# Cross-attention megakernel: ones filled in two parts, values projected between keys, first keys loaded by groups, mask summed ahead of the loop

## The diff under test

GpSimd fills the rows of ones of the first head's ring half ahead of the layer norm and those of the other half behind it. SyncE reads back each group of key chunks (3, 3, 3 and 4) as soon as its own chunks are stored, with the next group's stores issued first. TensorE projects a chunk of values behind each chunk of keys, and ScalarE moves each to `v_all` at once. The mask is read by ScalarE's own DMA queue into `spare`, a part of `big`, and summed behind the projections and before the exponentials; SyncE no longer reads it there.

```diff
         mask_stage = [flat3(probs)[:, n * MCH * TQ // 4:(n + 1) * MCH * TQ // 4].bitcast(U8) for n in range(2)]
-        mask_junk = flat3(probs)[:, 3 * TQ:3 * TQ + MCH * TQ // 4].bitcast(BF16)
...
+        sum_stage = [spare[:, n * MCH * TQ // 4:(n + 1) * MCH * TQ // 4].bitcast(U8) for n in range(2)]
+        sum_junk = spare[:, 2 * MCH * TQ // 4:3 * MCH * TQ // 4].bitcast(BF16)
         gate_t = spare[0:E, KST * PARTS * HALF:KST * PARTS * HALF + TQ]
...
-        RING_SET = 4 + 2 * KRING, 6 + 2 * KRING
+        RING_SET, ONES_SET = 2 + 2 * KRING, (2, 4, 6)
...
-            def store_k(l):
-                for c in range(NCH):
+            def store_k(l, c0=0, c1=NCH):
+                for c in range(c0, c1):
                     sp.wait_ge(sem(f"k_split{l}"), c + 1)
...
-            def check_mask():
-                for c in range(NFULL // MCH):
-                    if c > 1:
-                        sp.wait_ge(sem("mask_summed"), c - 1)
-                    sp.dma_start(mask_stage[c % 2].rearrange("p (t q) -> p t q", q=TQ),
-                                 a["mask_t"][c * MCH * P:(c + 1) * MCH * P, :].rearrange("(t p) q -> p t q", p=P)
...
-            def ready(l, what):
+            def ready(l, what, c1=NCH):
...
                     for n in range(KST):
-                        sp.wait_ge(sem(f"k_stored{l}_{n}"), 16 * len(range(n, NCH, KST)))
-
-            def load_first(l):
-
-                sp.wait_ge(sem("ring_set"), RING_SET[l])
-                ready(l, "k")
-                if l:
...
-                    for g in range(len(K_GROUPS)):
-                        load_keys(l, 0, g)
-                    store_q(l)
-                ready(l, "q")
-                load_queries(l, 0)
-                if l == 0:
-                    for g in range(len(K_GROUPS)):
-                        load_keys(l, 0, g)
-                load_queries(l, 1)
+                        sp.wait_ge(sem(f"k_stored{l}_{n}"), 16 * len(range(n, c1, KST)))
+
+            def load_first0():
+
+                for g, (c0, c1) in enumerate(K_GROUPS):
+                    if g == 0:
+                        store_k(0, 0, c1)
+                        sp.wait_ge(sem("ring_set"), RING_SET)
+                        ready(0, "q")
+                        load_queries(0, 0)
+                    if g + 1 < len(K_GROUPS):
+                        store_k(0, *K_GROUPS[g + 1])
+                    ready(0, "k", c1)
+                    load_keys(0, 0, g)
+                load_queries(0, 1)
                 for g in range(len(K_GROUPS)):
-                    load_keys(l, 1, g)
-                load_queries(l, 2)
+                    load_keys(0, 1, g)
+                load_queries(0, 2)
+
...
+            def load_first1():
+                ...
...
             sp.dma_start(x_sb[:, :, :], a["x"].rearrange("(t p) c -> p t c", p=P)).then_inc(sem("x_in"), 16)
             setup()
             store_q(0)
-            store_k(0)
-            load_first(0)
-            check_mask()
+            load_first0()
             load_heads(0)
             store_k(1)
             sp.wait_ge(sem("v_proj1"), NCH)
...
+            chain, ones_set = [0], [0]
 
             def link(ins):
                 chain[0] += 1
                 ins.then_inc(sem("pool_chain"), 1)
                 pool.wait_ge(sem("pool_chain"), chain[0])
 
-            def set_ring(l):
-
-                wide = E * TQ if l else KRING * KW
-                if l:
-                    pool.wait_ge(sem("gated0"), 2 * E * 4)
-                cleared = []
-                if l == 0:
-                    cleared += [k_ring[row:row + 32, off + TK:off + KW] for row in (0, HB) for off in range(0, KRING * KW, KW)]
-                    cleared += [q_ring[row:row + 32, :] for row in (KR, HB + KR)]
+            def set_ones(l, c0, c1):
+
+                for row in (KR, HB + KR):
+                    ones_set[0] += 1
+                    nc.gpsimd.memset(k_ring[row:row + 32, c0:c1].bitcast(F32), 1.0).then_inc(sem("ones_set"), 1)
+                    pool.wait_ge(sem("ones_set"), ones_set[0])
+
+            def set_ring():
+
+                cleared = [k_ring[row:row + 32, off + TK:off + KW] for row in (0, HB) for off in range(0, KRING * KW, KW)]
+                cleared += [q_ring[row:row + 32, :] for row in (KR, HB + KR)]
                 for n, part in enumerate(cleared):
                     nc.gpsimd.memset(part.bitcast(F32), 0.0).then_inc(sem("ring_set"), 1)
                     pool.wait_ge(sem("ring_set"), n + 1)
-                for n, row in enumerate((KR, HB + KR)):
-                    nc.gpsimd.memset(k_ring[row:row + 32, 0:wide].bitcast(F32), 1.0).then_inc(sem("ring_set"), 1)
-                    pool.wait_ge(sem("ring_set"), RING_SET[l] - 1 + n)
 
             def constants():
                 link(nc.gpsimd.memset(ident_f[:, :], 0.0))
                 nc.gpsimd.affine_select(out=ident_f[:, :], in_=ident_f[:, :], compare_op=ALU.not_equal, fill=1.0,
                                         base=0, pattern=[[-1, P]], channel_multiplier=1).then_inc(sem("ident"), 1)
                 pool.wait_ge(sem("ident"), 1)
-                set_ring(0)
+                set_ring()
+                set_ones(0, 0, KW)
                 for e in range(E):
                     nc.gpsimd.memset(rank[:, e:e + 1], float(E - e)).then_inc(sem("rank"), 1)
                 nc.gpsimd.memset(ones_f[:, :], 1.0).then_inc(sem("rank"), 1)
...
                 pool.wait_ge(sem("rank"), E + 4)
 
             constants()
-            set_ring(1)
+            pool.wait_ge(sem("xn_q0"), QT)
+            set_ones(0, KW, 2 * KW)
+            pool.wait_ge(sem("gated0"), 2 * E * 4)
+            set_ones(1, 0, E * TQ)
 
 
         @block.scalar
         def _(act):
             A = nc.scalar.activation
-
-            def project_k():
-                for c in range(NCH):
-                    w = chunk_w[c]
-                    act.wait_ge(sem("k_proj0"), c + 1)
-                    if c >= KST:
-                        act.wait_ge(sem(f"k_stored0_{c % KST}"), 16 * (c // KST))
-                    A(k_st[0][:, c % KST, 0, 0:w], ps[:, c % 2, 0:w], ACT.Identity, bias=b_col[:, 0, 1:2]).then_inc(sem("k_evac0"), 1)
 
             def set_v(c):
 
+            def project_kv():
+                for c in range(NCH):
+                    w = chunk_w[c]
+                    act.wait_ge(sem("k_proj0"), c + 1)
+                    if c >= KST:
+                        act.wait_ge(sem(f"k_stored0_{c % KST}"), 16 * (c // KST))
+                    A(k_st[0][:, c % KST, 0, 0:w], ps[:, c % 2, 0:w], ACT.Identity, bias=b_col[:, 0, 1:2]).then_inc(sem("k_evac0"), 1)
+                    set_v(c)
+
             def std_of(tag):
+            def load_mask(c):
+
+                if c > 1:
+                    act.wait_ge(sem("mask_summed"), c - 1)
+                if c < NFULL // MCH:
+                    act.dma_start(sum_stage[c % 2].rearrange("p (t q) -> p t q", q=TQ),
+                                  a["mask_t"][c * MCH * P:(c + 1) * MCH * P, :].rearrange("(t p) q -> p t q", p=P)
+                                  ).then_inc(sem(f"mask_in{c % 2}"), 16)
+                else:
+                    act.dma_start(sum_stage[c % 2][0:TAIL, 0:TQ], a["mask_t"][NFULL * P:TK, :]).then_inc(sem(f"mask_in{c % 2}"), 16)
+
             def sum_mask(c):
 
                 act.wait_ge(sem(f"mask_in{c % 2}"), 16 * (c // 2 + 1))
                 rows, n = (P, MCH * TQ // 2) if c < NFULL // MCH else (TAIL, TQ // 2)
                 if c:
                     act.wait_ge(sem("mask_summed"), c)
-                A(mask_junk[0:rows, 0:n], mask_stage[c % 2][0:rows, 0:2 * n].bitcast(U16), ACT.Copy,
+                A(sum_junk[0:rows, 0:n], sum_stage[c % 2][0:rows, 0:2 * n].bitcast(U16), ACT.Copy,
                   accum_out=m_sum[0:rows, c:c + 1]).then_inc(sem("mask_summed"), 1)
 
             def evacuate(l, h):
...
             A(g_tanh[:, :], g_raw[:, :], ACT.Tanh).then_inc(sem("g_tanh"), 1)
             act.wait_ge(sem("att_w_in0"), ATT_IN)
             project_q(0)
-            project_k()
-            for c in range(NCH):
-                set_v(c)
-                if c < NFULL // MCH + 1:
-                    sum_mask(c)
-            act.wait_ge(sem("mask_summed"), NFULL // MCH + 1)
+            load_mask(0)
+            project_kv()
+            load_mask(1)
+            for c in range(NFULL // MCH + 1):
+                sum_mask(c)
+                if c + 2 <= NFULL // MCH:
+                    load_mask(c + 2)
             exp_all(0)
             for n in range(KST):
                 act.wait_ge(sem(f"k_stored1_{n}"), 16 * len(range(n, NCH, KST)))
...
                               start=False, stop=True, skip_group_check=True)
 
             def attention(l, masked):
+                pe.wait_ge(sem("ones_set"), ONES_SET[2 * l])
+                pe.wait_ge(sem(f"k_split{l}"), NCH)
                 for i, unit in enumerate(FIRST_UNITS):
+                    if l == 0 and i == NU:
```

(51 more changed lines are left out.)

## The program it belongs to

```python
# x (1,1024,128), ctx_1024 (1,6404,128), mask (1,1,1024,6404) bool
q, k, v = layernorm(x) @ Wq.T + bq, ctx @ Wk.T + bk, ctx @ Wv.T + bv     # per head: 8 columns
energy = where(mask, q_h @ k_h.T, -1e20)                                  # mask in the second block only
x = x + tanh(g_xattn[l]) * ((softmax(energy / sqrt(8)) @ v_h).concat() @ Wo.T + bo)
x = x + tanh(g_ffn[l]) * experts_top2(layernorm(x))                       # l = 0 and 1
```

## Where the time went without the edit

| | before |
|---|---|
| time, median of 3 | 2705.45 us (2705.42 to 2705.73) |
| profiled execution | 2710.2 us |
| its span | 2708.1 us |
| granted TensorE clock, mean | 0.941 |
| PE busy (share of the span) | 2494.6 us (92%) |
| DVE busy | 2161.4 us (80%) |
| ACT busy | 1939.4 us (72%) |
| POOL busy | 41.2 us (2%) |

### One profiled run, no edit

How to read it: one execution, slowest core, us unless ns; L and a number is a source line. 1 busy time by engine, 2 the same in 40 slices (tenths; PEclk the granted TensorE clock), 3 DMA queues, 4 the chain that set the end, 5 groups by cost and what they waited for, 6 DMA issues and landing times.

```text
span 2708.1 us, 51412 instructions
## 1 busy us (share of the span) xinstructions
PE 2494.6 (92%) x21338; PEld 967.9 (36%) x21340; DVE 2161.4 (80%) x2211; ACT 1939.4 (72%) x3545; POOL 41.2 (2%) x28
## 2 busy tenths in 40 slices
PE   2389999999999999997893899999999999999979
PEld 1243333333333333343441333333333333333334
DVE  5468999999999999944434899999999999999234
ACT  2058888888888888874330188888888888888932
POOL 4000000000000000000010000000000000000000
PEclk8559999999999999999895699999999999999989
DMA  7120000000000000003101000000000000000010
GB/s 251 68 78 23 29 29 29 27 28 28 29 29 29 28 28 28 20 32 113 63 0 61 11 27 28 29 29 29 29 28 28 28 29 29 29 29 14 2 63 8
DMA packets 38612, 102.86 MB, mean 38 GB/s; under 512 B 4164, under 2 KB 14936, under 8 KB 38120
## 3 DMA queue, kind: packets, MB, share of 16 engines
q1 hardware_dynamic: 36936, 99.14, 10.0%
q10 hardware_dynamic: 1440, 0.40, 0.1%
HBM read 83.72 MB, written 15.80 MB: 37 GB/s over the span
## 4 chain that ended last, share of the span: by engine, by line
PE 64%; DVE 29%; SPq 3%; DMA 3%; issue 1%; ACT 1%; POOL 1%; ACTq 0%; DVEq 0%; POOLq 0%
DVE m_part L657 26%; PE ps L976 23%; PE ps L928 19%; PE ps L947 10%; PE ps L1074 4%; PE ps L1082 3%; SPq L297 2%; PE ps L888 1%; DMA q_parts<-probs 1%; PE ps L918 1%; SPq L306 1%; DMA probs<-in_mask_t 1%; PE ps L880 1%; PE ps L995 1%; DVE probs L613 1%
## 5 line engine op out<-in xcount | busy, mean ns | idle before, releaser
L657 DVE TENSOR_REDUCE m_part<-ps 128x2 f32<-128x1024 f32 (+1 forms) x1664 | 1933.7, 1184 | 209.0 <-PE ps L947 199.7
L495 ACT ACTIVATE probs<-ps 128x512 f32<-128x512 f32 (+1 forms) x3264 | 1763.8, 595 | 325.2 <-PE ps L928 213.6
L976 PE MATMUL ps<-probs,v_all 128*9 128x256 f32 x13056 | 1014.2, 383 | 1.7 <-ACT o_raw L475 0.5
L928 PE MATMUL ps<-q_ring,k_ring 35*128 35x512 f32 x3264 | 871.1, 498 | 0.6 <-ACT q_ring L484 0.4
L947 PE MATMUL ps<-k_ring,q_ring 33*128 33x512 f32 (+1 forms) x3328 | 733.7, 420 | 94.6 <-DVE m_part L657 36.2
L928 PEld LDWEIGHTS ps<-q_ring,k_ring 35*128 35x128 f32 x3264 | 349.5, 183 | 697.2 <-ACT probs L495 603.3
L947 PEld LDWEIGHTS ps<-k_ring,q_ring 33*128 33x128 f32 x3328 | 350.9, 194 | 183.2 <-DVE m_part L657 110.1
L976 PEld LDWEIGHTS ps<-probs,v_all 128*9 128x9 f32 x13056 | 195.3, 89 | 551.4 <-ACT probs L495 466.0
L792 DVE TENSOR_TENSOR probs<-probs,k_ring 128x512 f32<-128x512 f32 x64 | 43.6, 691 | 64.9 <-ACT probs L528 56.6
L678 DVE RECIPROCAL r_den<-ps 128x8 f32<-128x8 f32 x32 | 6.6, 207 | 110.6 <-PE ps L955 110.6
L482 ACT ACTIVATE q_ring<-ps 3x512 fp32r<-3x512 f32 x32 | 18.8, 587 | 102.2 <-PE ps L918 101.5
(11 more groups left out here) (122 smaller groups left out, 598.3 us busy)
## 6 DMA issues: line engine op xcount, KB each, us to landing
k_ring<-k_parts SPq DMA_DIRECT2D x384, 96.0 KB
k_ring<-k_parts SPq DMA_DIRECT2D x128, 112.2 KB
k_ring<-gate_rows SPq DMA_DIRECT2D x16, 512.0 KB, 7.3
probs<-in_mask_t SPq DMA_DIRECT2D x10, 640.0 KB, 4.4
k_parts<-probs SPq DMA_DIRECT2D x12, 512.0 KB, 3.1
k_parts<-big SPq DMA_DIRECT2D x12, 512.0 KB, 3.1
q_ring<-q_parts SPq DMA_DIRECT2D x128, 32.0 KB
big<-in_w SPq DMA_DIRECT2D x1, 2048.0 KB, 10.7
```

Source lines behind the costliest of these rows:

```text
L495: A(probs[0:k, n % PSLOTS, HALF * half:HALF * half + HALF], ps[0:k, e_bank(unit), :], ACT.Exp, scale=SCALE).then_inc(sem(f"exp_done{l}"), 1)
L657: V.tensor_reduce(m_part[:, h % 2, :, p, c], mx(n % 2)[:, :, 0:chunk_w[c]], AX.X, ALU.max).then_inc(sem(f"mx_done{l}"), 1)
L928: pe.matmul(bank, k_ring[row:row + ROWS_EXP, koff:koff + P], q_ring[row:row + ROWS_EXP, qoff:qoff + HALF], start=not masked, stop=True).th ...
L976: mm = pe.matmul(ps[32 * g:32 * g + VW, 7, 0:QGW], v_all[:, t, h, :], probs[:, n % PSLOTS, QGW * g:QGW * g + QGW], start=(t == 0), stop=(t ...
```

## Measured

New time over old: 0.9893, so faster.

| | before | after |
|---|---|---|
| time, median of 7 | 2705.73 us | 2697.02 us |
| ratio, 95% interval | | 0.9893 [0.9844, 0.9942] |
| first max unit of the first block | 71.25 us | 69.56 us |
| first scores | 193.98 us | 152.12 us |

Executions of some 3290 to 3400 us, in which TensorE's granted clock stays at 0.50 through long parts of a main loop, are left out of the comparisons and of the ratio, though two of them are among the seven behind the median of 2697.02 us; there were two in twenty-one of the kernel before, three in thirteen of the changed kernel, two in four of the kernel before with a pause and one in five of the changed kernel with key reads held back, and the traces of the changed kernel and of the last one are of such executions.

What follows compares the result with a forecast made beforehand. The main loop was taken to run at its own pace and only start sooner, when the first scores can begin. Savings of 11 + 32 + 16 = 59 us gave 2646 us, range 2632 to 2663.

Steps and rivals of the forecast that it cites:

- The stall and the values: Ahead of the first scores: TensorE's wait for ScalarE gone, 32 us saved; VectorE's idling behind every fourth unit gone, 16 us.
- the fill: Layer norm ahead of the projections: with half the ones fill ahead of it, queries and keys projected up to 11 us sooner.
- the first max unit at 60 us: Start of the first loop: first max unit at about 60 us instead of 71.25, so 11 us saved.
- the exponentials should not wait: Beside the first loop: eleven mask sums take about 45 us from near 60 us, the sixty units about 70.
- The way to a slower kernel that the prediction named: Mask reads beside key loads land some 14 us apart; sums end near 215 us, time 2726 us; slower: chance 0.03.

## Review

### Why the prediction fell short

The prediction was 2646 us (2632 to 2663), from a first loop that starts 11 us sooner and runs 48 us shorter, with the mask's sums hidden beside it. The mechanism was right: the main loop is moved, not changed, and in all runs but those of a second group of times, about 30 us longer, the time follows the start of its scores; what makes the second group stays open. The main cause of the gain is the first loop (the units that give the maxima, ahead of the first scores), 51.3 us shorter because no value projection and no wait for ScalarE lies in it; about 17 us of the forecast are missing because ScalarE's mask sums now end 11 us behind the first loop, and because the first max unit is 9.3 us later than forecast.

| start of the first scores, sooner by | forecast | measured |
|---|---|---|
| first max unit: 71.25 to 69.56 us | 11 | 1.7 |
| first loop: 122.7 to 71.5 us | 32 + 16 | 51.3 |
| wait for the mask's sums | 0 | -11.1 |
| sum: 193.98 to 152.12 us | 59 | 41.9 |

(The first loop is taken from its first unit to the first scores before, 193.98 - 71.25, and to the end of the idle matmuls after, 141.04 - 69.56.) Of the 41.9 us the lower group of runs (2666.26 to 2670.24 us) shows about 39 (2705.73 - 2666.78, the medians); the rest is within the spread of the kernel before (2702.54 to 2710.91 us). With only two of the mask reads left the scores were 52.2 us sooner than before and the time was 52.8 us less; with the expert weights also read later it was 57.3 and 58.2 us (one run).

**Right: the stall and the values.** The 31.72 us that TensorE waited for a bank of values, and the gaps behind every fourth unit, are gone: VectorE runs the 52 units of the first head without a break, in 57.16 us.

**Right in mechanism, lost at once: the fill.** That the first layer norm would end 11 us sooner with half the fill of ones behind it held (18.68 instead of 29.55 us). Only half of that came from the scaling that the prediction named, which was done some 2 us behind the fill beside it both times and took 7.21 instead of 12.65 us. The other half came from the step ahead of it, which took 3.40 instead of 9.05 us and ended together with the first of the two fill instructions, at 10.95 instead of 16.39 us. VectorE's splits of queries and keys took 0.75 to 0.82 us each beside the second fill. The Trainium skill (GPSIMD Engine Reference, Specifications) says that GpSimd shares its SBUF interface with VectorE and that only some VectorE instructions contend; the trace agrees: the steps of the layer norm were held up, the splits were not.

**Mis-sized: the first max unit at 60 us.** The prediction let the 11 us of the layer norm through to the first unit in full. It came at 69.56 us, 1.7 us sooner. The stores of queries and keys, now ready 11 us sooner, stand in SyncE's queue behind 4 MB of expert weights, and ScalarE waits 10.59 us for the first to land. With the weights read later the first unit came 7.1 us sooner. The prediction saw that reads of keys share this queue, gave that no price, and did not look at what already stood in it. What it set against it, that the first group of keys no longer waits for all stores, gave nothing: the first unit follows the split of the last chunk, which ended only at 69.46 us, as ScalarE had waited 5.71 us for a store to free its staging slot.

**Failed: "the exponentials should not wait".** The prediction put this wait at nothing, with eleven sums done about 45 us after 60. It took the 4.4 us in which a mask read landed when SyncE's queue was free of keys. Beside the reads of the second head's keys and queries the median was 17.1 us; the sums ended at 150.7 us, and TensorE stood idle for 11.07 us. Holding those reads back brought 4.4 us again and ended the sums at 119.7 us; the second head's keys then came late, and the time was 2658 to 2666 us. With nine of the eleven mask reads left out the wait was gone and the time was 2655 to 2657 us, inside the range. The Trainium skill (DMA: Bandwidth & Descriptors, Issuing engines are not separate DMA queues) says that queues of different engines run on the same 16 DMA engines and interleave; the run with the held reads agrees. Why small reads stretch a mask read so far is not shown: from 92 to 124 us the engines were busy for 37 to 48% of the time only. The way to a slower kernel that the prediction named was this very cost, mask reads 14 us apart; they were 10.2 us apart (the second to the ninth sum start from 73.17 to 144.43 us), so most was hidden.

**Not foreseen: two groups of times.** The lower group lies some 4 us above the range because of this wait and the late first unit; three of ten runs on two chips took about 30 us more (2696.51 to 2698.84 us). Their mean granted clock is 0.931 to 0.932, against 0.946 to 0.950 in the others. By an estimate from the two levels of the clock, a mean of 0.9315 over 2696 us is 369 us at half clock (2 x 0.0685 x 2696), against 277 us for 0.948 over 2665 us. So some 90 us more were spent at 1.2 GHz; where, no trace shows. The theory that the wait loses the clock and so makes the spread is not shown. Against it, a like pause put into the kernel before cost about 9 us in the two executions that can be compared, and one of the two traces of the changed kernel has its clock back 8 us behind the first scores. For it, none of twelve runs without the idle wait (reads left out, held back, or matmuls put into the wait) lies near 2697 us, and the kernel before has no second group either (2701.42 to 2711.10 us in nineteen). But each of the three kinds has only four runs, and chance alone would give three in ten beside none in twelve about once in thirteen. It stays open.

### What to carry to other kernels

Before work is moved ahead of a loop, list what already stands in the DMA queue that it will wait on: being ready 11 us sooner gave 1.7 us, and 7.1 us of what was lost lay in 4 MB that nobody needed yet. A duration from issue to landing holds only for the traffic that it was measured beside; one that was 4.4 us with no key reads beside it was 17.1 us next to small reads of another queue. Work that is hidden beside a loop needs its end compared with the loop's end at that price.

### What the runs showed of the hardware

TensorE's granted clock falls at the start of the main loop even where the engine did not stand idle ahead of it: with idle matmuls through the wait it was 1.00 until the first scores, 0.50 in the stretch from 156 to 160 us, and 0.90 in that from 164 to 168 us. With a pause ahead it was 0.50 as the scores began; it was back within 8 us in two traces (pauses of 10.44 and 9.44 us) and only at about 1608 us in a third (11.07 us). Nor does it take a pause for the low clock to last: in the second of these three traces the second main loop, whose scores follow idle matmuls without a gap, is at 0.50 from 1600 to 2640 us, while the first, behind the pause, is at 1.00 from 200 to 1000 us. The Trainium skill (TensorE: Matmul & The Clock Gate, Part 1: The HAM clock gate) says that the gate's observation runs free of the kernel, so that the same kernel warms up at different points in different runs; no run here shows whether that is behind the unequal mean clocks of the ten runs of one kernel (0.931 to 0.950).
